# ScalarE takes both banks of the last tile of three batch pairs, and the last batch is finished, normalised and stored in two pieces

## The chip, the cores and the metric

The kernel runs on one core of one Trainium2 chip. The metric is the device time of one execution in microseconds. Before the change the median of three runs is 2648.74 us (2648.65 to 2649.03).

## The reference

The input is `x` of 8 batches x 1024 nodes x 64 channels and a symmetric 0/1 adjacency `adj` of 1024 x 1024. Four graph layers follow one another, each as a residual with a layer norm:

```python
x = layernorm(x + L0(x, adj))   # 8-head graph attention, then an output attention
x = layernorm(x + L1(x, adj))   # Chebyshev orders I, A, 2AA-I with per-node weights
x = layernorm(x + L2(x, adj))   # three steps of message passing
x = layernorm(x + L3(x, adj))   # attention over edges, then elu
```

The change lies in the last two thirds of this, above all in L3:

```python
h = input @ W
e = leaky_relu(s_src[:, :, None] + s_dst[:, None, :], 0.2)
attention = softmax(where(adj > 0.5, e, -9e15), axis=2)
h_prime = attention @ h
return elu(h_prime)
```

`layernorm` takes the mean and the variance over the 64 channels of each node.

## The kernel before

The first function, `attention_stream`, computes L0 and its norm; it takes about 1880 us and is not touched. `late_layers` computes L1 to L3 for four pairs of batches (`PAIRS = 4`, a pair has 2 x 8 = 16 tiles of 128 nodes, `TILES = 16`). It is written by hand as a software pipeline: each engine runs one loop over slots, and a period has `SLOTS = 22` slots. In period p the Chebyshev layer of pair p runs, beside it the message passing of pair p-1, and beside that the edge attention of pair p-2. The last pair's passing starts 4 slots and its edge attention 5 slots earlier. What stands in an engine's queue is set by these loops alone; an engine executes its queue in order and waits on semaphores.

The edge attention (`edge_start`, `edge_steps`) handles one tile T per slot. ScalarE makes the leaky scores of a tile (`raise_tile`, L1391), VectorE adds the mask and takes the row maximum (`maximum`, L1222), ScalarE takes the exponential with the row sum (`exponent`, L1397). TensorE then transposes the tile's 8 blocks into two banks of PSUM (`turn_tile`, L1036), four blocks each. Each bank is copied to SBUF: in the first three pairs bank 0 by VectorE (`take_tile`, L1230) and bank 1 by ScalarE (`take_tile`, L1380), in the last pair both by VectorE. Two tiles make a quarter Q: TensorE multiplies it with the values (`mixing`, L1048), ScalarE copies the product (`take_mix`, L1404), TensorE turns it back (`back`, L1056), VectorE divides by the row sums (`take_back`, L1237 and L1240). When the four quarters of a batch U are in, `finish(U)` applies elu: Relu and Exp on ScalarE (L1408, L1410), two sums on VectorE (L1246, L1250). The norm follows in four parts: `centre` (VectorE L1119, L1121) in the same slot, `square` (ScalarE L1300) and `variance` (VectorE L1128, L1130) one slot later, `root` (ScalarE L1306, L1308) and `scale` (VectorE L1136) two slots later. The sync engine then stores the batch (L857).

TensorE's results of 512 columns or less go through four PSUM banks in strict rotation (`thin_bank`: the n-th use takes bank n mod 4 and waits until the use four before has been emptied). The order of the uses around slot 66, where pair 0's last tile T = 15 is transposed, is: tile 15 bank 0, tile 15 bank 1, x of pair 3 in two halves (L922), `back` of quarter 6 (L1056), first order of pair 3 half 0 (L928), `mixing` of quarter 7 (L1048), x of pair 1 for its edge attention in two halves (L1008), first order half 1 (L928), `back` of quarter 7. So `back` of quarter 6 uses the bank that tile 15's bank 0 was in.

The last tiles of pairs 0, 1 and 2 are T = 15, 31 and 47, in slots 66, 88 and 110. In slot 66 VectorE has, in its queue, the last product sum of pair 2 (L1186), the variance of pair 1's third norm, the centring of pair 2's second norm (slot 65), and then the copy of tile 15's bank 0. Where a norm starts is a table, `norm_from`: batch 7 starts its finish in slot 105 + 7 + 18 = 130 (`FINISH_ODD`), one slot after the last `take_back`.

Of the kernel before, what the change touches and what calls it, by code (L numbers as in the profile page):

```python
# [22 lines left out]
ACT = mybir.ActivationFunctionType  # L23
AX = mybir.AxisListType

P = 128
B = 8
# [4 lines left out]
NT = N // P  # L32
HALF = N // 2
QUARTER = N // 4
PAIRS = B // 2
TPH = NT // 2
# [17 lines left out]
def at(base, index, size):  # L54

    if isinstance(index, int):
        return slice(base + index * size, base + (index + 1) * size)
    return bass.ds(index * size + base, size)
# [630 lines left out]
def late_layers(nc, k, x_cur, graph_t, space, out, embedding, weight, bias, value, W1, b1, W2, b2, W, a):  # L689

    SLOTS = 22
    PRODUCTS, PASSING, TILES_FROM, PREPARE = 6, 6, 7, 2
    DH = EMB // 2
    TILES = 2 * NT
# [16 lines left out]
    def edge_start(e):  # L711
        return SLOTS * (e + 2) - (5 if e == PAIRS - 1 else 0)
# [15 lines left out]
        return [(e, slot - edge_start(e) - TILES_FROM) for e in range(PAIRS)  # L728
                if -3 <= slot - edge_start(e) - TILES_FROM <= TILES + 2]

    FINISH_ODD = (20, 20, 20, 18)
    norm_from = {n: (0, n + 2) for n in range(2)}
    norm_from.update({SLOTS * p + SLOTS - 1: (1, p) for p in range(PAIRS)})
    norm_from.update({passing_start(p) + 5 * STEPS - 1: (2, p) for p in range(PAIRS)})
    norm_from.update({edge_start(U // 2) + TILES_FROM + (FINISH_ODD[U // 2] if U % 2 else 10): (3, U) for U in range(B)})
    END = max(norm_from) + 3

    def starting(slot, kind):
# [3 lines left out]
    with ExitStack() as local:  # L742
# [56 lines left out]
        def thin_filled(engine, *job):  # L799
            bank, use = thin_at[job]  # L800
            engine.wait_ge(thin_full[bank], use)
            return thin[:, bank, :], thin_free[bank]

        def thin_taken(engine, *job):
            bank, use = thin_at[job]
            engine.wait_ge(thin_free[bank], use)
# [16 lines left out]
        def quarter_row(Q, g):  # L823
            return space[:, RING + 2 * (Q % 2) + g, :].rearrange("p (t n) -> p t n", t=TPH)

        def norm_places(kind, n, i):
            if kind < 3:
                shape = "p (t b) -> p t b"
                return x_pair(n), [s[:, i % 2, :].rearrange(shape, t=NT) for s in (total, var, std)], \
                    tmp.rearrange("p (t b) c -> p t b c", t=NT)  # L830
            return x_cur[:, :, n, :], [s[:, i % 2, 0:NT] for s in (total, var, std)], attended[:, n % 2]

        @block.sync
        def _(sync):
            sync.dma_start(emb[:, :, :], embedding.rearrange("(t p) d -> p t d", p=P)).then_inc(emb_in, 16)
            sync.dma_start(bias_in[:, :], bias).then_inc(emb_in, 16)
            for order in range(ORDERS):
                for q in (0, C):
                    sync.dma_start(w[q:q + C, order, :].rearrange("p (d o) -> p d o", d=EMB),
                                   weight[:, order].rearrange("d i o -> i d o")).then_inc(w_in, 16)  # L840
            sync.wait_ge(cleared, 3)
            sync.dma_start(b2r[:, :], b2.unsqueeze(0).broadcast_to([P, C])).then_inc(mp_in, 16)
            sync.dma_start(b2c[:, :], b2.unsqueeze(1)).then_inc(mp_in, 16)
            sync.dma_start(wn1[:, 0:2 * C], W1).then_inc(mp_in, 16)
            sync.dma_start(wn2[0:C, C:P], W2).then_inc(mp_in, 16)
            sync.dma_start(wn2[C:P, 0:C], W2).then_inc(mp_in, 16)
            for q in range(2):
                sync.dma_start(wn1[:, at(2 * C, q, C)], W1[:, 0:C]).then_inc(mp_in, 16)
                sync.dma_start(b1c[at(0, q, C), :], b1.unsqueeze(1)).then_inc(mp_in, 16)
            sync.dma_start(value_row[:, :, :], value.unsqueeze(1).broadcast_to([1, 3, C])).then_inc(mp_in, 16)  # L850
            for q in range(2):
                sync.dma_start(w2[at(0, q, C), at(0, q, C)], W).then_inc(edge_in, 16)
                sync.dma_start(a4[at(0, q, C), q:q + 1], a[0:C, :]).then_inc(edge_in, 16)
                sync.dma_start(a4[at(0, q, C), 2 + q:3 + q], a[C:P, :]).then_inc(edge_in, 16)
            for b in range(B):
                sync.wait_ge(normed[3], b + 1)
                sync.dma_start(out[b].rearrange("(t p) c -> p t c", p=P), x_cur[:, :, b, :]).then_inc(stored, 16)  # L857
            sync.wait_ge(stored, 16 * B)

        @block.tensor  # L860
        def _(pe):
# [245 lines left out]
        def _(dve):  # L1107
# [117 lines left out]
            def take_tile(T, g):  # L1225
                Q = T // 2
                bank, free = thin_filled(dve, "tile", T, g)
                if T % 2 == 0 and Q >= 2:
                    thin_filled(dve, "mix", Q - 2)
                dve.tensor_copy(quarter_row(Q, g)[:, :, at(0, T % 2, P)],  # L1230
                                bank.rearrange("p (t n) -> p t n", t=TPH)).then_inc(free, 1)
# [8 lines left out]
                dve.tensor_tensor(attended[:, U % 2, own, :], bank[:, 0:P].rearrange("p (t c) -> p t c", t=2),  # L1240
                                  row_inv[:, U % 4, own].unsqueeze(2).broadcast_to([P, 2, C]), ALU.mult).then_inc(free, 1)

            def finish(U):
                thin_taken(dve, "back", TPH * (U + 1) - 1)
                dve.wait_ge(elu_in, U + 1)
                dve.scalar_tensor_tensor(out=elu[:, :, :], in0=attended[:, U % 2], scalar=0.0, in1=elu[:, :, :],  # L1246
                                         op0=ALU.max, op1=ALU.add).then_inc(elu_sum, 1)
                dve.wait_ge(elu_sum, U + 1)
                place = x_cur[:, :, U, :]
                dve.scalar_tensor_tensor(out=place, in0=elu[:, :, :], scalar=-1.0, in1=place,  # L1250
                                         op0=ALU.add, op1=ALU.add).then_inc(x_sum, 1)
                dve.wait_ge(x_sum, U + 1)

            for slot in range(END):
                period, s = divmod(slot, SLOTS)
# [7 lines left out]
                    take_score_weights()  # L1263
                for e, j in edge_steps(slot):
                    if 0 <= j < TILES:
                        take_tile(TILES * e + j, 0)
                        if e == PAIRS - 1:
                            take_tile(TILES * e + j, 1)
                if c is not None and s >= PRODUCTS:
# [25 lines left out]
        def _(act):  # L1295
# [76 lines left out]
                act.activation(dst[:, 1, :], banks.rearrange("p h n -> p (h n)"), ACT.Copy).then_inc(free, 1)  # L1372
                wide_taken(act, "dst", 2 * e + 1)

            def take_tile(T):
                Q = T // 2
                bank, free = thin_filled(act, "tile", T, 1)
                if T % 2 == 0 and Q >= 2:
                    thin_filled(act, "mix", Q - 2)
                act.activation(quarter_row(Q, 1)[:, :, at(0, T % 2, P)],  # L1380
                               bank.rearrange("p (t n) -> p t n", t=TPH), ACT.Copy).then_inc(free, 1)

            def raise_tile(T):
# [19 lines left out]
                bank, free = thin_filled(act, "mix", Q)  # L1403
                act.activation(mixed[:, Q % 2, :], bank[:, 0:QUARTER], ACT.Copy).then_inc(free, 1)  # L1404

            def finish(U):
                thin_taken(act, "back", TPH * (U + 1) - 1)
                act.activation(elu[:, :, :], attended[:, U % 2], ACT.Relu, scale=-1.0).then_inc(negative, 1)  # L1408
                act.wait_ge(negative, U + 1)
                act.activation(elu[:, :, :], elu[:, :, :], ACT.Exp, scale=-1.0).then_inc(elu_in, 1)  # L1410

            for slot in range(END):
                period, s = divmod(slot, SLOTS)
# [7 lines left out]
                        exponent(TILES * e + j + 1)  # L1421
                for e, j in edge_steps(slot):
                    if e < PAIRS - 1 and 0 <= j < TILES:
                        take_tile(TILES * e + j)
                if prepared is not None and stage == 0:
                    take_edge_x(prepared)
                if prepared is not None and stage == 1:
# [112 lines left out]
```

## Time and profile before

| | |
|---|---|
| median of three runs | 2648.74 us |
| profiled execution | 2649.41 us |
| its span | 2647.6 us |
| mean granted TensorE clock | 0.983 of full speed |
| TensorE matmul busy | 2544.5 us (96%) |
| VectorE busy | 2066.3 us (78%) |
| ScalarE busy | 1680.7 us (63%) |
| GpSimd busy | 1170.4 us (44%) |

The times of the rows further down count from the start of the span. The profiled execution took 0.67 us more than the median, so a difference that is worked out from its rows is set against 2649.41 first. TensorE's busy share is an average over the whole span: it is near 100% in most of it and much lower in the last 75 us, where only the last pair's edge attention is left. The clock is given in parts of full speed, which is 2.4 GHz; 0.50 is the lower of its two levels, 1.2 GHz, and a figure between is a mean over both.

### The profile page before, as it was taken

The numbers are of one execution on the slowest core, as the hardware profiler recorded it, in microseconds if no ns is written. First come the engines' busy times: TensorE is split into PE (matmuls) and PEld (weight loads), VectorE is DVE, ScalarE is ACT, GpSimd is POOL, SyncE is SP. The second block draws the span as 40 slices with busy tenths as digits, with TensorE's granted clock in tenths as the row PEclk, the third lists the DMA queues.
The fourth block names the chain that finished last, engine by engine and source line by source line (L and its number), as shares of the span: only waits on it lengthen the run. The fifth ranks groups of instructions, "written<-read, shape, count | busy, mean of one in ns | idle before, by whom it ended". The sixth has DMA issues, their size and how long they took to land. (4 is left out here: it accounts for less than half of the span.)

```text
span 2647.6 us, 37278 instructions
## 1 busy us (share of the span) xinstructions
PE 2544.5 (96%) x13307; PEld 1290.0 (49%) x13307; DVE 2066.3 (78%) x3211; ACT 1680.7 (63%) x3052; POOL 1170.4 (44%) x382
## 2 busy tenths in 40 slices
PE   7999999999999999999999999999899999998886
PEld 4545455454545455545454545445434445444454
DVE  6988888898889888888888988987474546457357
ACT  5777777777777777777777777776201144244475
POOL 4555565566556556656555655555410100100100
PEclk8999999999999999999999999999899999999998
DMA  3000000000000000000000000000100000000000
GB/s 108 13 13 10 12 9 9 13 5 13 13 9 9 13 9 9 9 13 13 9 13 13 9 13 11 11 9 1 28 1 1 0 1 1 4 5 5 5 5 13
DMA packets 106635, 30.47 MB, mean 12 GB/s; under 512 B 96150, under 2 KB 97238, under 8 KB 106454
## 3 DMA queue, kind: packets, MB, share of 16 engines
q1 hardware_dynamic: 106454, 28.08, 5.0%
q8 instruction: 111, 1.82, 0.4%
q14 instruction: 70, 0.57, 0.1%
HBM read 25.70 MB, written 2.36 MB: 11 GB/s over the span
## 5 line engine op out<-in xcount | busy, mean ns | idle before, releaser
L681 POOL TENSOR_SCALAR st_floor_l<-st_tiles 128x1024 bf16<-128x1024 f32 x288 | 1045.5, 3630 | 746.4 <-DVE st_tiles L439 746.4
L566 ACT ACTIVATE turned<-st_turn 128x512 f32<-128x512 f32 x1152 | 595.2, 603 | 409.0 <-PE st_turn L339 408.9
L439 DVE TENSOR_TENSOR st_tiles<-st_S,graph 128x1024 f32<-128x1024 f32 x576 | 680.7, 1214 | 195.2 <-PE st_S L329 195.2
L559 ACT ACTIVATE st_tiles<-st_tiles,st_neg_max 128x1024 f32<-128x1024 f32 x576 | 661.4, 1161 | 27.5 <-DVE st_neg_max L452 27.5
L339 PEld LDWEIGHTS st_turn<-ident,st_tiles 128*128 128x128 f32 x4608 | 493.6, 141 | 255.8 <-issue 151.7
L339 PE MATMUL st_turn<-ident,st_tiles 128*128 128x128 f32 x4608 | 578.4, 279 | 4.2 <-ACT st_tiles L559 3.8
L329 PE MATMUL st_S<-st_x_t,st_q 64*128 64x512 f32 x2048 | 512.3, 619 | 5.0 <-DVE st_tiles L439 3.6
L362 PE MATMUL st_mix<-turned,x_cur 128*64 128x512 f32 x2048 | 492.9, 602 | 0.0
L452 DVE CUSTOM_DVE_ANT_0 st_tiles<-st_tiles,st_floor_l 128x1024 f32<-128x1024 f32 x288 | 351.7, 1221 | 0.0
L452 DVE CUSTOM_DVE_ANT_0 st_tiles<-st_tiles,st_floor_e 128x1024 f32<-128x1024 f32 x288 | 351.3, 1220 | 0.0
L362 PEld LDWEIGHTS st_mix<-turned,x_cur 128*64 128x64 f32 x2048 | 129.4, 136 | 318.8 <-issue 318.5
L329 PEld LDWEIGHTS st_S<-st_x_t,st_q 64*128 64x128 f32 x2048 | 177.8, 187 | 171.8 <-issue 149.6
L1186 DVE SCALAR_TENSOR_TENSOR x_cur<-la_wide,la_emb,x_cur 128x128 f32<-128x128 f32 x512 | 178.7, 350 | 106.1 <-PE la_wide L960 89.9
L444 DVE TENSOR_SCALAR st_floor_e<-st_tiles 128x1024 bf16<-128x1024 f32 x288 | 199.1, 691 | 7.5
L960 PE MATMUL la_wide<-la_w,la_order 64*128 64x512 f32 x768 | 181.0, 605 | 3.4 <-DVE x_cur L1186 2.8
L978 PE MATMUL la_thin<-turned,la_v 128*128 128x512 f32 x384 | 173.7, 606 | 2.0 <-DVE la_v L1201 2.0
L1484 POOL COPY la_odd<-graph 64x512 f32<-64x512 f32 x16 | 13.5, 841 | 300.7 <-ACT graph L1352 300.3
L1340 ACT ACTIVATE la_even<-la_thin 64x512 f32<-64x512 f32 x24 | 14.2, 590 | 174.8 <-PE la_thin L978 174.8
L559 ACT ACTIVATION_READ_ACCUMULATOR st_tiles<-st_tiles,st_neg_max 128x1 f32 x576 | 120.2, 209 | 0.0
L978 PEld LDWEIGHTS la_thin<-turned,la_v 128*128 128x128 f32 x384 | 72.4, 194 | 96.7 <-issue 93.0
L960 PEld LDWEIGHTS la_wide<-la_w,la_order 64*128 64x128 f32 x768 | 69.3, 186 | 90.9 <-issue 77.6
L1468 POOL COPY la_v<-x_cur 128x1024 f32<-128x1024 f32 x4 | 4.1, 1036 | 236.2 <-DVE x_cur L1136 236.2
(173 smaller groups left out, 2106.7 us busy)
## 6 DMA issues: line engine op xcount, KB each, us to landing
st_scale<-st_scratch SPq DMA_DIRECT2D x128, 128.0 KB, 3.2
graph<-in_adj SPq DMA_DIRECT2D x8, 512.0 KB, 7.8
x_cur<-in_x SPq DMA_DIRECT2D x8, 256.0 KB, 4.8
out<-x_cur SPq DMA_DIRECT2D x8, 256.0 KB, 2.6
la_w<-in_L_gnn_weight SPq DMA_DIRECT2D x6, 256.0 KB, 4.4
st_scratch<-st_row_inv SPq DMA_DIRECT2D x64, 4.0 KB
st_head_w<-in_L_gnn_Wh SPq DMA_DIRECT2D x2, 256.0 KB, 4.0
st_out_w<-in_L_gnn_W_out SPq DMA_DIRECT2D x1, 256.0 KB, 10.0
```

The source lines that it names most:

```text
L329: last = pe.matmul(S[:, side, at(0, half, HALF)], own, x_t[rows, batch(u) % 2, at(0, half, HALF)], start=True, stop=True)
L339: last = pe.transpose(bank[:, at(0, j, P)], tiles[:, t % RING, at(0, g * TPH + j, P)], k["ident"][:, :])
L362: last = pe.matmul(mix[half * C:(half + 1) * C, :], value, weights_t[:, u % 2, m, at(0, half, HALF)], start=m == 0, stop=m == NT - 1)
L439: dve.tensor_tensor(tiles[:, t % RING, :], S[:, slot, :], k["graph"][:, i, :], ALU.mult).then_inc(taken[slot], 1)
L444: dve.tensor_scalar(floor_e[:, p % 2, :], tiles[:, early(p) % RING, :], 0.0, NEG_HEADS, ALU.is_equal, ALU.mult).then_inc(floor_e_in, 1)
L452: dve.tensor_tensor_reduce(tiles[:, t % RING, :], tiles[:, t % RING, :], floor[:, p % 2, :], -1.0, BIG, ALU.add, ALU.min, neg_max[:, u % 4 ...
L559: act.activation(tiles[:, t % RING, :], tiles[:, t % RING, :], ACT.Exp, bias=neg_max[:, u % 4, i:i + 1], scale=-1.0, accum_out=row_sum[:, ...
L566: act.activation(weights_t[:, u % 2, g * TPH:(g + 1) * TPH, at(0, i, P)], bank.rearrange("p (t n) -> p t n", t=TPH), ACT.Copy).then_inc(fr ...
L681: pool.tensor_scalar(floor_l[:, p % 2, :], tiles[:, late(p) % RING, :], 0.0, NEG_HEADS, ALU.is_equal, ALU.mult).then_inc(floor_l_in, 1)
L960: last = pe.matmul(bank[:, q, :], orders[order][rows, at(0, t, P)], w[rows, order, at(0, d_half, HALF)], start=order == 0, stop=order == O ...
L978: last = pe.matmul(bank, v[:, m, 0:P], graph_t[:, m, at(0, half, HALF)], start=m == 0, stop=m == NT - 1)
L1186: last = dve.scalar_tensor_tensor(out=acc, in0=banks[:, :, at(0, j, C)], scalar=emb[:, t, d:d + 1], in1=acc, op0=ALU.mult, op1=ALU.add)
```

## The change

Three edits are made in `late_layers`.

- In the first three pairs ScalarE copies both banks of the pair's last tile (T = 15, 31, 47), and VectorE neither. The other 15 tiles of a pair, and the last pair, stay as they were.
- The last batch is finished in two pieces: node tiles 0 to 5 (its first three quarters) and node tiles 6 and 7 (its last quarter). Each piece has its own Relu, Exp, sums, norm and store. The first piece starts in slot 112 + 15 = 127, the slot of `back` of quarter 30, and the second in slot 112 + 17 = 129, the slot of `back` of quarter 31, directly behind `take_back`. Before, the one finish started in slot 130.
- The store of the last batch becomes one of 6 tiles (192 KB) and one of 2 tiles (64 KB).

```diff
-    FINISH_ODD = (20, 20, 20, 18)
+    FINISH_ODD = (20, 20, 20, 17)
...
-    norm_from.update({edge_start(U // 2) + TILES_FROM + (FINISH_ODD[U // 2] if U % 2 else 10): (3, U) for U in range(B)})
+    pieces = [(U, 0, NT) for U in range(B - 1)] + [(B - 1, 0, NT - 2), (B - 1, NT - 2, NT)]
+    norm_from.update({edge_start(U // 2) + TILES_FROM + (15 if end < NT else FINISH_ODD[U // 2] if U % 2 else 10): (3, n)
+                      for n, (U, _, end) in enumerate(pieces)})
...
-            return x_cur[:, :, n, :], [s[:, i % 2, 0:NT] for s in (total, var, std)], attended[:, n % 2]
+            U, first, end = pieces[n]
+            return x_cur[:, first:end, U, :], [s[:, i % 2, first:end] for s in (total, var, std)], attended[:, U % 2, first:end]
...
-            for b in range(B):
-                sync.wait_ge(normed[3], b + 1)
-                sync.dma_start(out[b].rearrange("(t p) c -> p t c", p=P), x_cur[:, :, b, :]).then_inc(stored, 16)
-            sync.wait_ge(stored, 16 * B)
+            for n, (b, first, end) in enumerate(pieces):
+                sync.wait_ge(normed[3], n + 1)
+                sync.dma_start(out[b].rearrange("(t p) c -> p t c", p=P)[:, first:end], x_cur[:, first:end, b, :]).then_inc(stored, 16)
+            sync.wait_ge(stored, 16 * len(pieces))
...
-            def finish(U):
-                thin_taken(dve, "back", TPH * (U + 1) - 1)
-                dve.wait_ge(elu_in, U + 1)
-                dve.scalar_tensor_tensor(out=elu[:, :, :], in0=attended[:, U % 2], scalar=0.0, in1=elu[:, :, :],
+            def finish(n):
+                U, first, end = pieces[n]
+                own = slice(first, end)
+                thin_taken(dve, "back", TPH * U + end // 2 - 1)
+                dve.wait_ge(elu_in, n + 1)
+                dve.scalar_tensor_tensor(out=elu[:, own, :], in0=attended[:, U % 2, own], scalar=0.0, in1=elu[:, own, :],
...
-                        take_tile(TILES * e + j, 0)
+                        if e == PAIRS - 1 or j < TILES - 1:
+                            take_tile(TILES * e + j, 0)
...
-            def take_tile(T):
+            def take_tile(T, g):
...
-                        take_tile(TILES * e + j)
+                        if j == TILES - 1:
+                            take_tile(TILES * e + j, 0)
+                        take_tile(TILES * e + j, 1)
```

ScalarE's queue around slots 66 and 67 before. `turned<-la_thin` is the copy of a bank of a transposed tile, `la_order<-la_thin 128x512 x2` the copy of pair 3's transposed x, `la_tmp<-x_cur` the square of pair 2's second norm, the two `la_std` rows a root.

```order
L1380 ACTIVATE turned<-la_thin 128x4x128
L1324 ACTIVATE la_order<-la_thin 128x512 x2
L1300 ACTIVATE la_tmp<-x_cur 128x1024
L1306 ACTIVATE la_std<-la_var 128x16
L1308 ACTIVATE la_std<-la_std 128x16
L1328 ACTIVATE la_order<-la_thin 128x512
```

The same place of ScalarE's queue in the changed kernel, whose lines are 6 higher:

```order
L1386 ACTIVATE turned<-la_thin 128x4x128 x2
L1330 ACTIVATE la_order<-la_thin 128x512 x2
L1306 ACTIVATE la_tmp<-x_cur 128x1024
L1312 ACTIVATE la_std<-la_var 128x16
L1314 ACTIVATE la_std<-la_std 128x16
L1334 ACTIVATE la_order<-la_thin 128x512
```

One copy has become two, and nothing else of ScalarE's queue has moved here. VectorE's queue at the same place before, from the last product sum of pair 2 (L1186) over the variance (`la_var`), the centring (`la_total`, `x_cur<-la_total`) and the bank's copy (L1230) to the scaling of pair 1's third norm (L1136):

```order
L1186 SCALAR_TENSOR_TENSOR x_cur<-la_wide,la_emb,x_cur 128x128 x8
L1128 TENSOR_REDUCE la_var<-la_tmp 128x16
L1130 TENSOR_SCALAR la_var<-la_var 128x16
L1119 TENSOR_REDUCE la_total<-x_cur 128x16
L1121 SCALAR_TENSOR_TENSOR x_cur<-la_total,x_cur 128x8x128
L1230 COPY turned<-la_thin 128x4x128
L1136 TENSOR_TENSOR x_cur<-x_cur,la_std 128x8x128
```

And in the changed kernel, whose lines are 3 higher:

```order
L1189 SCALAR_TENSOR_TENSOR x_cur<-la_wide,la_emb,x_cur 128x128 x8
L1131 TENSOR_REDUCE la_var<-la_tmp 128x16
L1133 TENSOR_SCALAR la_var<-la_var 128x16
L1122 TENSOR_REDUCE la_total<-x_cur 128x16
L1124 SCALAR_TENSOR_TENSOR x_cur<-la_total,x_cur 128x8x128
L1139 TENSOR_TENSOR x_cur<-x_cur,la_std 128x8x128
```

The copy of the bank is gone from between the centring and the scaling. The end of ScalarE's queue before, from the last two copies of a product (L1404, quarters 30 and 31) over Relu and Exp (L1408, L1410) and the square (L1300) to the root:

```order
L1404 ACTIVATE graph<-la_thin 128x256 x2
L1408 ACTIVATE graph<-graph 128x512
L1410 ACTIVATE graph<-graph 128x512
L1300 ACTIVATE graph<-x_cur 128x512
L1306 ACTIVATE la_std<-la_var 128x8
L1308 ACTIVATE la_std<-la_std 128x8
```

And in the changed kernel:

```order
L1410 ACTIVATE graph<-la_thin 128x256
L1416 ACTIVATE graph<-graph 128x384
L1418 ACTIVATE graph<-graph 128x384
L1306 ACTIVATE graph<-x_cur 128x384
L1410 ACTIVATE graph<-la_thin 128x256
L1312 ACTIVATE la_std<-la_var 128x6
L1314 ACTIVATE la_std<-la_std 128x6
L1416 ACTIVATE graph<-graph 128x128
L1418 ACTIVATE graph<-graph 128x128
L1306 ACTIVATE graph<-x_cur 128x128
L1312 ACTIVATE la_std<-la_var 128x2
L1314 ACTIVATE la_std<-la_std 128x2
```

The copy of quarter 31's product now stands behind the Relu, the Exp and the square of the first piece. On VectorE the reciprocal and the division of quarter 31 stand behind the scaling of the first piece in the same way.

## Rows read from the trace of the kernel before

**Rows 1.** Waits from 2120 to 2648 us: who waited for whom, us, times, longest.
```profile
PE la_thin L1056 <- DVE turned L1230: 5.5, 1, 5.5
```

**Rows 2.** Timeline around slot 66: start, duration, engine, line, operation [idle before, releaser].
```profile
2262.32 1.04 PE L922 MATMUL la_thin<-ident,x_cur 128*128 128x128 f32 x8
2262.52 0.60 ACT L1380 ACTIVATE turned<-la_thin 128x512 f32<-128x512 f32 x1 [0.28 <-PE la_thin L1036]
...
2268.07 0.68 DVE L1230 COPY turned<-la_thin 128x512 f32<-128x512 f32 x1
...
2268.90 1.08 PE L1056 MATMUL la_thin<-dups,graph 128*128 128x64 f32 x4 [5.55 <-DVE turned L1230]
...
2269.63 1.23 DVE L1136 TENSOR_TENSOR x_cur<-x_cur,la_std 128x1024 f32<-128x1024 f32 x1 [0.87 <-ACT la_std L1308]
...
2279.86 1.09 PE L1008 MATMUL la_thin<-ident,x_cur 128*128 128x128 f32 x8
```

**Rows 3.** The chain that ended last, slots 66 to 68: start, us, what.
```profile
2269.99 8.06 PE la_thin L928 x16
2278.05 1.88 PE la_thin L1048 x16
...
2280.95 6.87 PE la_thin L928 x16
2287.82 0.39 PE la_thin L1056 x4
```

**Rows 4.** Windows: stretch, length, busy time by engine, granted clock (PEclk), DMA.
```profile
2268.90:2272.20 3.30, 3.30 (x7) 2.00 (x8) 2.54 (x4) 0.66 (x3) 0.00 (x0) 0.51 0.02 5
2272.20:2288.00 15.80, 15.80 (x58) 7.66 (x57) 1.65 (x4) 2.53 (x7) 4.31 (x5) 1.00 0.00 0
```

**Rows 5.** Windows behind slot 67 and from the last pair's second tile on.
```profile
2288.00:2440.00 152.00, 149.41 (x701) 76.67 (x701) 91.99 (x211) 67.93 (x112) 9.09 (x9) 1.00 0.02 4
...
2578.00:2630.00 52.00, 37.31 (x245) 26.26 (x245) 44.06 (x85) 37.42 (x59) 0.00 (x0) 0.84 0.05 11
```

**Rows 6.** Timeline around slot 88.
```profile
2446.22 3.62 PE L1048 MATMUL la_thin<-turned,graph 128*64 128x256 f32 x16 [5.91 <-DVE turned L1230]
...
2450.09 1.23 DVE L1136 TENSOR_TENSOR x_cur<-x_cur,la_std 128x1024 f32<-128x1024 f32 x1
...
2453.49 1.97 PE L969 MATMUL la_thin<-ident,la_v 128*128 128x128 f32 x8 [2.62 <-POOL la_v L1472]
```

**Rows 7.** Timeline around slot 110.
```profile
2573.81 0.58 ACT L1380 ACTIVATE turned<-la_thin 128x512 f32<-128x512 f32 x1
...
2574.29 1.01 ACT L1372 ACTIVATE graph<-la_wide 128x1024 f32<-128x1024 f32 x1
...
2577.67 1.09 PE L1036 MATMUL la_thin<-ident,turned 128*128 128x128 f32 x8 [1.02 <-ACT turned L1397]
```

**Rows 8.** Timeline of the last 14 us.
```profile
2633.61 0.15 DVE L1237 RECIPROCAL la_row_inv<-la_row_sum 128x2 f32<-128x2 f32 x1
2633.80 0.29 DVE L1240 TENSOR_TENSOR graph<-la_thin,la_row_inv 128x128 f32<-128x128 f32 x1
...
2636.05 0.38 ACT L1404 ACTIVATE graph<-la_thin 128x256 f32<-128x256 f32 x1 [3.78 <-PE la_thin L1048]
...
2637.25 0.29 DVE L1240 TENSOR_TENSOR graph<-la_thin,la_row_inv 128x128 f32<-128x128 f32 x1 [3.09 <-PE la_thin L1056]
2637.58 0.63 ACT L1408 ACTIVATE graph<-graph 128x512 f32<-128x512 f32 x1 [1.14 <-DVE graph L1240]
...
2641.87 0.63 ACT L1300 ACTIVATE graph<-x_cur 128x512 f32<-128x512 f32 x1 [3.00 <-DVE x_cur L1121]
...
2643.93 0.69 DVE L1136 TENSOR_TENSOR x_cur<-x_cur,la_std 128x512 f32<-128x512 f32 x1 [0.52 <-ACT la_std L1308]
```

**Rows 9.** DMA issues: size, count, KB each, median us to landing.
```profile
out<-x_cur SPq DMA_DIRECT2D x8, 256.0 KB, 2.6
...
la_emb<-in_L_gnn_embedding SPq DMA_DIRECT2D x1, 64.0 KB, 2.2
```

More of the change, by code:

```diff
@@ L1241, in take_back @@
                                   row_inv[:, U % 4, own].unsqueeze(2).broadcast_to([P, 2, C]), ALU.mult).then_inc(free, 1)
-            def finish(U):
-                thin_taken(dve, "back", TPH * (U + 1) - 1)
-                dve.wait_ge(elu_in, U + 1)
-                dve.scalar_tensor_tensor(out=elu[:, :, :], in0=attended[:, U % 2], scalar=0.0, in1=elu[:, :, :],
+            def finish(n):
[4 more added lines that the diff above has]
+                dve.scalar_tensor_tensor(out=elu[:, own, :], in0=attended[:, U % 2, own], scalar=0.0, in1=elu[:, own, :],
                                          op0=ALU.max, op1=ALU.add).then_inc(elu_sum, 1)
-                dve.wait_ge(elu_sum, U + 1)
-                place = x_cur[:, :, U, :]
-                dve.scalar_tensor_tensor(out=place, in0=elu[:, :, :], scalar=-1.0, in1=place,
+                dve.wait_ge(elu_sum, n + 1)
+                place = x_cur[:, own, U, :]
+                dve.scalar_tensor_tensor(out=place, in0=elu[:, own, :], scalar=-1.0, in1=place,
                                          op0=ALU.add, op1=ALU.add).then_inc(x_sum, 1)
-                dve.wait_ge(x_sum, U + 1)
+                dve.wait_ge(x_sum, n + 1)
             for slot in range(END):
@@ L1373, in take_destinations @@
                 wide_taken(act, "dst", 2 * e + 1)
-            def take_tile(T):
+            def take_tile(T, g):
                 Q = T // 2
-                bank, free = thin_filled(act, "tile", T, 1)
+                bank, free = thin_filled(act, "tile", T, g)
                 if T % 2 == 0 and Q >= 2:
                     thin_filled(act, "mix", Q - 2)
-                act.activation(quarter_row(Q, 1)[:, :, at(0, T % 2, P)],
+                act.activation(quarter_row(Q, g)[:, :, at(0, T % 2, P)],
                                bank.rearrange("p (t n) -> p t n", t=TPH), ACT.Copy).then_inc(free, 1)
@@ L1404, in take_mix, with finish @@
                 act.activation(mixed[:, Q % 2, :], bank[:, 0:QUARTER], ACT.Copy).then_inc(free, 1)
[L1406 to L1410, printed above, removed]
+            def finish(n):
+                U, first, end = pieces[n]
+                own = slice(first, end)
+                thin_taken(act, "back", TPH * U + end // 2 - 1)
+                act.activation(elu[:, own, :], attended[:, U % 2, own], ACT.Relu, scale=-1.0).then_inc(negative, 1)
+                act.wait_ge(negative, n + 1)
+                act.activation(elu[:, own, :], elu[:, own, :], ACT.Exp, scale=-1.0).then_inc(elu_in, 1)
             for slot in range(END):
```

## The prediction

> **What bounds the kernel now.** I read the shares of the page first: TensorE is busy 96% of the span, so nearly everywhere a copy that changes engine is worth nothing, and only the places count where TensorE waits. The change touches four places after 2260 us, so I went to the waits of that part and looked for the line that the change takes from VectorE, L1230. In [rows 1] one single wait on it costs TensorE 5.5 us. The timeline shows where [rows 2]: TensorE has turned pair 3's x by 2263.36, and its next job, `back` of quarter 6, uses the bank that tile 15's bank 0 was in. ScalarE has emptied bank 1 by 2263.12, but VectorE empties bank 0 only at 2268.07 to 2268.75, since the copy stands in its queue behind a product sum, a variance and a centring. The chain that ended last runs through that copy and then stays on TensorE [rows 3]: from 2268.9 to 2288 TensorE is busy without a gap [rows 4], and from 2288 to 2440 it is busy 149.4 of 152 us while VectorE is busy 92.0 [rows 5]. So time taken out before 2268.9 should reach 2440 almost whole.
>
> **Place A, slot 66 (tile 15).** Removed: VectorE's copy ahead of the bank. Added: one more copy on ScalarE. ScalarE was idle for 0.28 us before L1380, and behind the copies of pair 3's x its next job, a square, waits for VectorE's centring, which ends at about 2268; the first bank's copy starts when its four transposes are done and the last product copy is over (about 2262.3), the second about 0.5 us later, so both banks are free at about 2263.4. TensorE's `back` then starts at about 2263.40, right behind L922. What follows on TensorE, start to start at full clock: `back` 0.39 and first order 6.87 (as the same two lines take at 2287.82 and 2280.95) and `mixing` 1.88 [rows 3]: 2263.40 + 0.39 + 6.87 + 1.88 = 2272.54 for the start of L1008, which was 2279.86 [rows 2]. Gain 7.3 us: 5.5 us of waiting, and 1.8 us because the wait had lowered the clock: the granted clock is 0.51 from 2268.9 to 2272.2 and 1.00 after it [rows 4], and `back` took 1.08 and the first order 8.06 there.
>
> What is late next? L1008 waits for the scaling L1136 on VectorE, done at 2270.86 [rows 2]. That scaling waits for ScalarE's root, which stands behind the square of VectorE's centring; the removed copy lay beside that square, so the scaling comes no earlier, but 2270.86 is 1.7 us before 2272.54. It does not bind. The copies of pair 3's x come 0.5 us later on ScalarE and delay nothing. Bounds for A: 5.5 us if the clock is low anyway, 7.4 at most.
>
> **Place B, slot 88 (tile 31).** It looks alike, 5.91 us of waiting for the same line, but the work that follows is gated elsewhere [rows 6]. `mixing` of quarter 15 can start at about 2441 instead of 2446.22. The next long work is pair 3's `states` (L969), which waits for GpSimd, that for the scaling L1136 at 2450.09, and that chain goes back over ScalarE and VectorE to the centring; the removed copy lies beside a ScalarE square there too. So L969 stays where it is against its surroundings, and the 5.9 us only move to another gap. Gain nothing; TensorE works less just before L969 (1.97 us, low clock), and a low clock might last a little longer. I take +0.2, from 0 to +0.5.
>
> **Place C, slot 110 (tile 47).** Here ScalarE itself leads: L1380, the destinations L1372, the raise and the exponential of the last pair's first tile, and TensorE waits 1.02 us for that exponential [rows 7]. A second copy in front adds 0.48 us (start of L1380 to start of L1372) to 0.58 (its duration). VectorE's relief is worth nothing, since its next maximum waits for ScalarE. I take +0.5, from 0 (if TensorE's next wait swallows it) to +1.1 (if it is paid twice).
>
> **Place D, the last 14 us.** Sizes: VectorE takes 0.29 us for 128 elements and 0.69 for 512 [rows 8], so 0.555 for 384; ScalarE 0.38 for 256 [rows 8] and 0.60 to 0.63 for 512 [rows 2, 8], so by the line through them about 0.30 for 128 and 0.51 for 384.
> Piece 1 starts when quarter 30 is divided: 2633.80 + 0.29 = 2634.09 [rows 8]. From Relu to the end of the square was 2637.58 to 2642.50, 4.92 us with three operations of ScalarE and four of VectorE. At 384 elements: 4.92 - 3 x 0.11 - 4 x 0.135 = 4.05, so the square ends at 2638.18. The product copy of quarter 31 was at 2636.05 and now stands behind that square: 2.1 us later, until 2638.55. TensorE's `back` is done by 2639.7 even at low clock. VectorE meanwhile does the variance; root and scaling of piece 1 are over at 2638.18 + (2644.62 - 2642.50) - 2 x 0.135 = 2640.03, and the reciprocal and the division behind them end at 2640.45 (0.15 and 0.29 [rows 8]). So the division, which ended at 2637.54, is 2.9 us later, and it is piece 1's own path and not the product copy that sets it.
> Piece 2: from the division's end to the end of the scaling was 7.08 us with three large operations of ScalarE and six of VectorE. At 128 elements: 7.08 - 3 x 0.33 - 6 x 0.40 = 3.69, so the last scaling ends at 2644.14 instead of 2644.62. That is -0.5. If small operations of ScalarE cost as much as 256 elements and 384 as much as 512, it is +0.6; if 128 elements cost half of what 256 do (0.19), it is -0.8.
> A rule speaks against this edit. By the Trainium skill (ScalarE: Activation LUTs, Rules for kernel authors) an activation costs about 0.3 us plus 0.83 ns an element, that is 0.41 us for 128 elements; by that price the tail would come out at about +0.1 instead of -0.5, an estimate from that page. The nearest rows, 0.38 for 256 and 0.63 for 512, lie below it (0.51 and 0.72 by the rule), so the sum goes by the rows.
> The final store shrinks from 256 to 64 KB; landings were 2.6 and 2.2 us at these sizes [rows 9]. I take -0.4, from -0.9 to 0. The store of piece 1 goes out at 2640.1 and is in flight for about 2.6 us, thus over before the second is issued.
>
> **Sum.** -7.3 + 0.2 + 0.5 - 0.5 - 0.4 = -7.5 us. Against the profiled execution's 2649.41 that is 2641.9; this execution lay 0.67 above the median, so against the median 2641.2. The ends of the terms: -7.4 + 0 + 0 - 0.8 - 0.9 = -9.1 and -5.5 + 0.5 + 1.1 + 0.6 + 0 = -3.3, which give 2639.6 and 2645.4. About 0.2%, 5.3 us, is what can be told from no change.
>
> **The rivals.**
> 1. Only the 5.5 us of waiting go and the clock does not come back (it is low behind slot 66 for another reason, or another part runs slow instead). For it: the places after it show clocks that fall after every gap. Against it: L922 ran at full clock up to the gap. Then -5.7 in all, 2643.0. Chance 0.13.
> 2. The gain at A is made and lost again before slot 88, since VectorE's product sums set the pace of pair 3 and not TensorE. For it: the chain before 2268 runs through those sums. Against it: VectorE is busy 92.0 of 152 us there and TensorE 149.4 [rows 5], and all of VectorE's work after 2272 comes from TensorE's. Then only B, C and D are left, -0.2: 2648.5. Chance 0.10.
> 3. Slower: ScalarE's second copy in slot 110 lengthens TensorE's wait before tile 48 from 1.0 to 1.5 us, and in the last pair, where TensorE has gaps anyway, the granted clock then stays low. From 2578 to 2630 TensorE is busy 37.3 of 52 us at 0.84 [rows 5]; at 0.50 throughout this would be 37.3 x 0.84 / 0.50 = 62.7 us of work, 10.7 more than the stretch has. That gives -7.5 + 10.7, 2651.9. It decides from a price of 7.5 us on, which is nearly a low clock in all of it. Against it: the clock was 0.84 with gaps of 1 to 3 us already. Chance 0.02.
> 4. The rule's price for small activations, or another small miss of D: -6.9, 2641.8, within the forecast's own range.
>
> **How the numbers follow.** The forecast (with 4) has 0.75; it lies between 2639.6 and 2643.4. Rival 1 reaches from 2642.3 to 2645.4, so half of it still counts as faster by over 0.2% (below 2643.4), as does some of what lies between. The range from 2639.4 to 2645.0 holds the forecast and most of rival 1. Faster by over 0.2%: 0.80; within 0.2%: 0.17, from the rest of rival 1 and rival 2; slower: 0.03.
>
> **What would show it.** A is right if the timeline has `back` of quarter 6 within 0.5 us of the end of L922 at about 2263.4, L1008 at about 2272.5 and a granted clock near 1.00 all the way; everything until slot 88 is then 7.3 us earlier. B is right if L969 still waits for GpSimd, now for longer, and starts 7.3 us earlier and no more. C is right if the exponential of tile 48 is only about 6.6 us earlier. D is right if the product copy of quarter 31 comes right behind a 384-element square and the last scaling is 0.5 us nearer. The forecast fails if L1008 waits for the scaling L1136, or if slot 88's centring is not about 7 us earlier.

## The result, and the profile after

The changed kernel takes 2642.07 us (median of 18 runs), the kernel before 2648.89 us (18 runs): a ratio of 0.9974, 95% interval 0.9967 to 0.9981, so 6.8 us less, between 5.0 and 8.7. The forecast was 7.5 us less and 2641.2 us, range 2639.4 to 2645.0.

The profiled execution of the changed kernel takes 2641.13 us with a span of 2639.3; before it was 2649.41 and 2647.6. That is 8.3 us less by either measure. The medians differ by less because single runs of either kernel scatter over 5 to 7 us.

The busy times of the page after (busy us, share of the span, instructions):

```profile
span 2639.3 us, 37292 instructions
PE 2542.3 (96%) x13307; PEld 1289.6 (49%) x13307; DVE 2065.3 (78%) x3215; ACT 1682.6 (64%) x3060; POOL 1170.4 (44%) x382
```

TensorE does the same 13307 matmuls in 2.2 us less busy time and in a span 8.3 us shorter, and VectorE and ScalarE are as busy as before to within 2 us. So the gain is waiting that went away, and some clock. The table by engine cannot show where; the timelines do. Lines of the changed kernel stand 3 higher on TensorE and VectorE and 6 higher on ScalarE (L1056 is L1059, L1380 is L1386).

Slot 66 in the timeline after, the rows that answer to [rows 2]:

```profile
2261.84 1.07 ACT L1386 ACTIVATE turned<-la_thin 128x512 f32<-128x512 f32 x2
2262.03 1.04 PE L925 MATMUL la_thin<-ident,x_cur 128*128 128x128 f32 x8
2262.90 0.56 PE L1059 MATMUL la_thin<-dups,graph 128*128 128x64 f32 x4
2263.29 7.08 PE L931 MATMUL la_thin<-turned,x_cur 128*128 128x512 f32 x16
...
2269.34 1.23 DVE L1139 TENSOR_TENSOR x_cur<-x_cur,la_std 128x1024 f32<-128x1024 f32 x1 [1.47 <-ACT la_std L1314]
...
2272.19 1.09 PE L1011 MATMUL la_thin<-ident,x_cur 128*128 128x128 f32 x8
```

ScalarE copies both banks in one go, `back` of quarter 6 (L1059) follows the transposes of pair 3's x without a gap and takes 0.56 us where it took 1.08, and the first order takes 7.08 instead of 8.27. The scaling L1139 ends at 2270.57, 1.6 us before it is needed at 2272.19. The window that answers to [rows 4] shows the clock and TensorE's full occupation:

```profile
2262.90:2272.10 9.20, 9.20 (x38) 4.36 (x36) 7.48 (x13) 3.13 (x8) 0.00 (x0) 1.00 0.01 2
```

The chain that ended last has moved with it. Before, it came to slot 66 over VectorE's sums, the norm and L1230 (start, us, what):

```profile
2268.15 0.61 DVE turned L1230
```

After, from 2255.86 to 2280 it stays on TensorE:

```profile
2255.86 0.65 PE la_thin L1039 x4
...
2262.19 0.87 PE la_thin L925 x8
2263.06 0.39 PE la_thin L1059 x4
```

Slot 88 after (beside [rows 6]):

```profile
2433.22 1.95 PE L1051 MATMUL la_thin<-turned,graph 128*64 128x256 f32 x16 [0.57 <-ACT turned L1386]
...
2440.60 1.97 PE L1011 MATMUL la_thin<-ident,x_cur 128*128 128x128 f32 x8 [5.44 <-DVE x_cur L1139]
...
2445.81 1.97 PE L972 MATMUL la_thin<-ident,la_v 128*128 128x128 f32 x8 [3.25 <-POOL la_v L1482]
```

Here the reader sees a wait that moves and is not removed. `mixing` (L1051) no longer waits 5.91 us for a bank; 5.44 us of waiting now stand in front of L1011, which needs VectorE's scaling, and L972 waits 3.25 us for GpSimd instead of 2.62. L972 starts 7.68 us earlier than L969 did, as L1011 had at slot 66 (7.67); 0.3 us of this come from work upstream of slot 66 that no edit touches.

Slot 110 after (beside [rows 7]), from the transposes of tile 47 on:

```profile
2564.92 1.09 PE L1039 MATMUL la_thin<-ident,turned 128*128 128x128 f32 x8
...
2566.70 1.07 ACT L1386 ACTIVATE turned<-la_thin 128x512 f32<-128x512 f32 x2
...
2567.66 1.03 ACT L1378 ACTIVATE graph<-la_wide 128x1024 f32<-128x1024 f32 x1
...
2571.06 1.09 PE L1039 MATMUL la_thin<-ident,turned 128*128 128x128 f32 x8 [1.02 <-ACT turned L1403]
```

Tile 47's transposes before:

```profile
2572.10 1.09 PE L1036 MATMUL la_thin<-ident,turned 128*128 128x128 f32 x8
```

From the start of the tile copy to the start of the destinations' copy ScalarE needs 0.96 us instead of 0.48. From the start of tile 47's transposes to those of tile 48 it is 6.14 us instead of 5.57: 0.57 lost.

The end after (beside [rows 8]):

```profile
2626.92 0.29 DVE L1243 TENSOR_TENSOR graph<-la_thin,la_row_inv 128x128 f32<-128x128 f32 x1
2627.25 0.52 ACT L1416 ACTIVATE graph<-graph 128x384 f32<-128x384 f32 x1 [1.85 <-DVE graph L1243]
...
2630.79 0.52 ACT L1306 ACTIVATE graph<-x_cur 128x384 f32<-128x384 f32 x1 [2.46 <-DVE x_cur L1124]
2631.22 0.36 ACT L1410 ACTIVATE graph<-la_thin 128x256 f32<-128x256 f32 x1
...
2632.62 0.56 DVE L1139 TENSOR_TENSOR x_cur<-x_cur,la_std 128x384 f32<-128x384 f32 x1 [0.51 <-ACT la_std L1314]
...
2633.28 0.29 DVE L1243 TENSOR_TENSOR graph<-la_thin,la_row_inv 128x128 f32<-128x128 f32 x1
2633.61 0.31 ACT L1416 ACTIVATE graph<-graph 128x128 f32<-128x128 f32 x1 [1.03 <-DVE graph L1243]
...
2636.99 0.29 DVE L1139 TENSOR_TENSOR x_cur<-x_cur,la_std 128x128 f32<-128x128 f32 x1 [0.51 <-ACT la_std L1314]
```

From the end of quarter 30's division to the end of the last scaling it is 2627.21 to 2637.28, 10.07 us; before it was 2634.09 to 2644.62, 10.53. From there to the end of the span it is 2.02 us, before 2.98.

The ledger of the two traces, after against before: -0.29 upstream of slot 66, -7.38 at slot 66 (from the start of pair 3's transposes, L922, to that of pair 1's, L1008: 10.16 us instead of 17.54), +0.49 between there and tile 47's transposes, +0.57 at slot 110, -0.27 in the last pair up to quarter 30's division, -0.46 in the two pieces, -0.96 in the landing of the last store. Together -8.30, the difference of the spans.

### The profile page after: what moved, and what is told of

Its sections match the earlier page's. It is cut to its first block and busy times, and to the rows that moved or that the text cites. A ratio compares the mean times of both kernels' runs of the same rounds, so it can differ in the third digit from the quotient of the medians.

```text
span 2639.3 us, 37292 instructions
## 1 busy us (share of the span) xinstructions
PE 2542.3 (96%) x13307; PEld 1289.6 (49%) x13307; DVE 2065.3 (78%) x3215; ACT 1682.6 (64%) x3060; POOL 1170.4 (44%) x382
```

## The experiments

Each kernel was timed beside the kernel before. Ratios are to the kernel before, with 95% intervals. Beside them stand local times of the profiled execution, from one instruction to another, since these repeat within a few hundredths where no clock change falls into them.

**The changed kernel once more.**

> The changed kernel once more, beside the three that take its edits apart. By the theory (the bank of tile 15 was freed late) it stands 6.5 to 8 us below the kernel before, and its span 8 us below. If the gain were a matter of one lucky profile, its span here would differ from 2639.3 by more than 2 us.

2643.16 us, ratio 0.9977 (0.9968 to 0.9986), span 2639.7. From L922 to L1008 (L925 and L1011 here), start to start, which brackets slot 66, it is 10.16 us as in the first profile of the change, against 17.54 before.

**Tile 15 alone.** The condition in both places is narrowed to pair 0, and the tail is as before:

```diff
-                        take_tile(TILES * e + j, 0)
+                        if e == PAIRS - 1 or j < TILES - 1 or e not in (0,):
+                            take_tile(TILES * e + j, 0)
...
-                        take_tile(TILES * e + j)
+                        if j == TILES - 1 and e in (0,):
+                            take_tile(TILES * e + j, 0)
+                        take_tile(TILES * e + j, 1)
```

> The kernel before, and only tile 15 (the last tile of pair 0) has both its banks copied by ScalarE. Theory: this alone carries the gain at slot 66, span 7.4 us shorter (5.5 of waiting, 1.8 to 1.9 of clock), time about 2641.5. Rival 1 (clock does not come back): 5.5 us shorter. Rival 2 (gain lost again before slot 88): no more than 1 us shorter.

2640.93 us, ratio 0.9967 (0.9955 to 0.9980), span 2638.5. The bracket is again 10.16 us against 17.54: 7.38 gained at slot 66 by this edit alone, all that the changed kernel gains there. Its TensorE timeline there:

```profile
2262.57 1.04 PE L922 MATMUL la_thin<-ident,x_cur 128*128 128x128 f32 x8
2263.44 0.56 PE L1056 MATMUL la_thin<-dups,graph 128*128 128x64 f32 x4
2263.83 7.09 PE L928 MATMUL la_thin<-turned,x_cur 128*128 128x512 f32 x16
...
2272.73 1.09 PE L1008 MATMUL la_thin<-ident,x_cur 128*128 128x128 f32 x8
```

Rivals 1 and 2 of the prediction fall: clock and wait both come back, and tile 47's transposes in slot 110 are still 6.91 us nearer to L922 than before. The span fell by 9.1, more than the 7.4 expected; the repeat below says where.

**Tiles 31 and 47 alone.** The same edit with `(1, 2)` for `(0,)`.

> The kernel before, and only tiles 31 and 47 have both banks copied by ScalarE. Theory: L969 still waits for GpSimd, so the 5.9 us at tile 31 only move; a few tenths are lost to a low clock and 0.5 us to ScalarE at tile 47: time 0.5 to 1.0 us longer, span the same way. The rival, that the waits at tiles 15 and 31 are of one kind and each is worth its length, has it 5 to 6 us shorter.

2651.68 us, ratio 1.0008 (0.9999 to 1.0017): about the same or a little slower, and not 5 us faster. The span of its profile is 2650.3, 2.7 us longer. In its trace the two waits of slot 88 look as in the changed kernel (TensorE's timeline):

```profile
2449.95 1.97 PE L1008 MATMUL la_thin<-ident,x_cur 128*128 128x128 f32 x8 [5.44 <-DVE x_cur L1136]
2455.16 1.97 PE L969 MATMUL la_thin<-ident,la_v 128*128 128x128 f32 x8 [3.24 <-POOL la_v L1475]
```

Against before, 0.4 us is lost by the next ScalarE copies after slot 88, 0.3 on the way to slot 110 and 0.48 there, 1.2 together. Another 1.7 us lie ahead of the edit, 0.9 upstream of slot 66 and 0.8 at slot 66, where this kernel is as before, and 0.2 came back in the last pair. The wait for L1230 is the same 5.55 us there, but the clock stays low for longer:

```profile
2269.77 1.09 PE L1056 MATMUL la_thin<-dups,graph 128*128 128x64 f32 x4 [5.55 <-DVE turned L1230]
...
2281.52 1.09 PE L1008 MATMUL la_thin<-ident,x_cur 128*128 128x128 f32 x8
```

That is 11.75 us where the kernel before took 10.96. Two waits of nearly equal length on the same line (5.5 and 5.9 us) are worth 7.4 us and nothing.

**The two pieces alone.** `pieces`, `FINISH_ODD`, `finish`, the norm places and the store as in the change, and the tile copies as before.

> The kernel before, and only the last batch's finish, norm and store in two pieces. Theory: the last scaling 0.5 us earlier from the division of quarter 30 on, and the last store's landing 1.0 us shorter as in the changed kernel: span 1.4 us shorter. If the shorter landing was chance, 0.5 to 0.9 us. The rule of 0.3 us plus 0.83 ns an element on ScalarE would make it 1.0 or less.

2647.99 us, ratio 0.9995 (0.9986 to 1.0003), which the timing alone cannot tell from no change. In the trace the part is clear, because everything up to quarter 30's division stands within 0.03 us of before (2633.78 against 2633.80): the last scaling ends at 2644.14 instead of 2644.62, the span at 2646.2 instead of 2647.6. So 0.48 in the pieces and 0.92 in the landing, 1.4 as expected.

**VectorE keeps the copy, in another place.** The kernel before with

```diff
-                        take_tile(TILES * e + j, 0)
+                        if (e, j) != (0, TILES - 1):
+                            take_tile(TILES * e + j, 0)
...
+                if (0, TILES - 2) in edge_steps(slot):
+                    take_tile(TILES - 1, 0)
                 if slot - 2 in norm_from:
                     scale(*norm_from[slot - 2])
```

> The kernel before, with one line moved: VectorE still copies bank 0 of tile 15, but directly behind the last product sum of slot 65, ahead of that slot's variance and centring. Theory (the place in VectorE's queue made the wait, not the engine): `back` of quarter 6 starts at about 2265 instead of 2268.9, right behind the copy (product sums until 2264.4, copy 0.68); the clock may still fall. The centring comes 0.7 us later, and with it the scaling L1136, which ends at about 2271.6 and still does not bind. Span 4 to 5.5 us shorter. If it were ScalarE's speed that mattered, nothing would change.

2644.55 us, ratio 0.9978 (0.9969 to 0.9986), span 2640.1. Around slot 66:

```profile
2260.70 3.05 DVE L1186 SCALAR_TENSOR_TENSOR x_cur<-la_wide,la_emb,x_cur 128x128 f32<-128x128 f32 x8
2261.63 1.04 PE L922 MATMUL la_thin<-ident,x_cur 128*128 128x128 f32 x8
...
2263.66 0.68 DVE L1230 COPY turned<-la_thin 128x512 f32<-128x512 f32 x1
...
2264.49 0.63 PE L1056 MATMUL la_thin<-dups,graph 128*128 128x64 f32 x4 [1.83 <-DVE turned L1230]
2264.96 7.08 PE L928 MATMUL la_thin<-turned,x_cur 128*128 128x512 f32 x16
...
2273.85 1.09 PE L1008 MATMUL la_thin<-ident,x_cur 128*128 128x128 f32 x8
```

`back` starts 2.86 us after L922 instead of 6.58, and the granted clock is 1.00 behind the gap of 1.8 us, so L1008 comes 12.22 us after L922 instead of 17.54: 5.3 us gained with the copy on the same engine. The place in VectorE's queue made the wait. Moving the copy to ScalarE gains 2 us more because VectorE is still busy with product sums (L1186) until 2263.75. The span fell by 7.5 us, more than the 4 to 5.5 expected: 0.7 us lie upstream of slot 66, and 1.5 between slots 66 and 110, where L969 ran at full clock.

**The clock by itself.** The kernel before with 32 transposes (`EXTRA`) put into the gap, behind `turn_x` of pair 3; they write the bank of x's second half once it is emptied, and nothing reads them:

```diff
+                    if c == PAIRS - 1:
+                        thin_taken(pe, "x", c, 1)
+                        spare = thin[:, thin_at["x", c, 1][0], :]
+                        for n in range(EXTRA):
+                            pe.transpose(spare[:, at(0, n % TPH, P)], x_tile(c, n % NT), k["ident"][:, :])
```

> The kernel before, with 32 extra transposes on TensorE in the gap of slot 66, behind the transposes of pair 3's x; they go into a bank that has just been emptied, and nobody reads them. They keep TensorE busy about 3.5 us from 2264.1 on, and the wait for VectorE's copy stays. Theory (1.8 us of the gain at slot 66 is the clock): `back` still starts at 2268.9 but takes 0.6 instead of 1.1 and the first order 7.0 instead of 8.3; span 1.8 us shorter. If the clock is low there for another reason, no change.

2647.65 us, ratio 0.9992 (0.9984 to 1.0001): not told from no change by timing, and its profiled execution had already lost 3.1 us by 2111 us, ahead of the edit. The local times speak:

```profile
2265.41 1.04 PE L923 MATMUL la_thin<-ident,x_cur 128*128 128x128 f32 x8
...
2267.24 3.71 PE L1098 MATMUL la_thin<-ident,x_cur 128*128 128x128 f32 x32 [0.80 <-ACT la_order L1330]
...
2271.99 0.63 PE L1057 MATMUL la_thin<-dups,graph 128*128 128x64 f32 x4 [1.04 <-DVE turned L1236]
2272.46 7.08 PE L929 MATMUL la_thin<-turned,x_cur 128*128 128x512 f32 x16
...
2281.36 1.09 PE L1009 MATMUL la_thin<-ident,x_cur 128*128 128x128 f32 x8
```

`back` starts 6.58 us after the x transposes as before, so the wait is whole. From `back` to L1009 it takes 9.37 us instead of 10.96. With nothing but useless work in the gap, 1.6 us come back, and they are kept to the end: this profile is 3.1 us behind at L922 and 1.4 at the end of the span. In the changed kernel the same stretch is 9.29. So of 7.4 us at slot 66, 5.7 are the wait and 1.7 the low clock that the idle gap had caused.

**One store for the last batch.** The changed kernel, but the last batch is stored whole behind both norms:

```diff
-            for n, (b, first, end) in enumerate(pieces):
-                sync.wait_ge(normed[3], n + 1)
+            for b in range(B):
+                sync.wait_ge(normed[3], b + 1 if b < B - 1 else len(pieces))
...
```

> The changed kernel, but the last batch is stored as a whole, 256 KB, behind both norms. Theory (the landing of 64 KB is 1.0 us shorter than that of 256 KB): last scaling to the end of the span 3.0 us instead of 2.0, all else the same; time 1 us more than the changed kernel. If the store's size does not matter: the same 2.0.

2643.37 us, ratio 0.9975 (0.9966 to 0.9984), span 2642.5. The last scaling ends at 2639.51, 2.99 us before the end of the span, as before the change (2.98). The kernels with the split store have 2.0 to 2.1. The landing of 64 KB is 0.95 us shorter than that of 256 KB, each in runs of 256 bytes (the 64 channels of a node). The time against the changed kernel is within the scatter.

**Tile 15 alone, profiled again.**

> The kernel with only tile 15 on ScalarE, once more. If its 2.5 us of extra gain in the last pair came from that execution's phase of the clock alone, the mixing of quarter 25 takes 2.7 to 3.1 us here and the span is 2 us more than 2638.5; if it belongs to this kernel, it takes 1.95 again.

2641.89 us, ratio 0.9970 (0.9960 to 0.9981), span 2639.7. The bracket around slot 66 is 10.16 us again. But the first execution had the mixing of quarter 25 at full speed (1.95 us), and this one has not:

```profile
2575.63 3.14 PE L1048 MATMUL la_thin<-turned,graph 128*64 128x256 f32 x16
```

The 12.5 us from tile 48's transposes on, in the first execution and then in this one (length, busy by engine, granted clock 1.00 and 0.86):

```profile
2571.01:2583.50 12.49, 9.16 (x76) 7.13 (x78) 10.35 (x22) 11.61 (x18) 0.00 (x0) 1.00 0.01 2
```

```profile
2569.56:2582.00 12.44, 9.11 (x61) 6.82 (x62) 10.13 (x22) 9.96 (x15) 0.00 (x0) 0.86 0.01 2
```

From tile 48's transposes to quarter 30's division the first execution took 2.5 us less than this one, which is within 0.01 us of before. This one gained at slot 88 instead. L1008 and L969 there, in the first execution and then in this one:

```profile
2442.72 1.24 PE L1008 MATMUL la_thin<-ident,x_cur 128*128 128x128 f32 x8
2446.37 1.92 PE L969 MATMUL la_thin<-ident,la_v 128*128 128x128 f32 x8 [2.41 <-POOL la_v L1475]
```

```profile
2443.05 1.97 PE L1008 MATMUL la_thin<-ident,x_cur 128*128 128x128 f32 x8
2446.71 1.10 PE L969 MATMUL la_thin<-ident,la_v 128*128 128x128 f32 x8 [1.69 <-POOL la_v L1475]
```

With L969 at full clock, tile 47's transposes come 1.8 us sooner behind slot 66 than in the first execution. So one and the same kernel is given the high clock in different places from execution to execution, worth 1.8 us here and 2.5 there, and the span came out 1.2 us longer where 2 were expected. No edit explains these.

**The kernel before, profiled again.**

> The kernel before, profiled once more. If the clock in the last pair is a matter of each execution's phase, the mixing of quarter 25 need not take 3.12 us again; if it belongs to the kernel, it does. Span within 1 us of 2647.6 in the second case.

Ratio 0.9999 (0.9990 to 1.0008), span 2647.8, and the mixing of quarter 25 took 3.10 us, as in the first profile (3.12). That would speak for a property of the kernel; the two profiles of the kernel with tile 15 alone show that the same kernel can differ there. With two profiles of each the question of how often stays open.

**Tile 15 and the two pieces**, without tiles 31 and 47 (the changed kernel with the condition `e in (0,)`).

> The changed kernel with tiles 31 and 47 as before, and nothing reordered: tile 15 on ScalarE and the last batch in two pieces. Theory (parts add up): division of quarter 30 to last scaling 10.1 us as in the changed kernel, landing 2.1; against the kernel with the interleaved pieces it is 1.9 us longer, and against the changed kernel 0.9 us shorter, plus up to 2.5 us if the granted clock in the last pair stays at 1.00 as it did where tile 47 was not delayed and slot 66 had no gap.

2640.84 us, ratio 0.9969 (0.9956 to 0.9981), span 2638.5. Quarter 30's division ends at 2626.33 and the last scaling at 2636.41: 10.08 us, as in the changed kernel. The span is 0.8 us below that of the changed kernel, as expected (0.9), but that is luck. This profile is 1.15 us later at slot 66 and 0.3 slower in the last pair; it is 1.76 us faster between slots 66 and 110, where L972 ran at full clock, and 0.57 at tile 47, the only part that the narrower condition is shown to save.

**Pieces interleaved.** That kernel, and on ScalarE quarter 31's product copy goes ahead of the first piece's square and the second piece's Relu and Exp ahead of the first piece's root; on VectorE quarter 31 is divided right behind the first piece's centring, and the second piece's sums and centring go ahead of the first piece's scaling:

```diff
+                if starting(slot - 1, 3) == B - 1:
+                    take_mix(QUARTERS * PAIRS - 1)
                 if slot - 1 in norm_from:
                     square(*norm_from[slot - 1])
+                if starting(slot, 3) == B:
+                    finish(B)
                 if slot - 2 in norm_from:
                     root(*norm_from[slot - 2])
...
+                if starting(slot, 3) == B:
+                    finish(B)
+                    centre(*norm_from[slot])
                 if slot - 2 in norm_from:
                     scale(*norm_from[slot - 2])
...
+                if starting(slot, 3) == B - 1:
+                    take_back(QUARTERS * PAIRS - 1)
...
```

> The changed kernel with tiles 31 and 47 as before (only tile 15 has both banks on ScalarE), and with the last two pieces interleaved: ScalarE copies quarter 31's product ahead of the first piece's square and does the second piece's Relu and Exp ahead of the first piece's root; VectorE divides quarter 31 right behind the first piece's centring and does the second piece's sums and centring ahead of the first piece's scaling. Theory: division of quarter 30 to last scaling about 8.2 us instead of 10.1, tile 47's copy saves 0.5, tile 31's 0.4: span about 2.8 us below the changed kernel's, about 2636.5. If the first piece's path still sets the end, only the 0.9 us of the tiles.

2637.77 us, ratio 0.9955 (0.9943 to 0.9968), span 2634.5. The end of its timeline:

```profile
2624.39 0.29 DVE L1243 TENSOR_TENSOR graph<-la_thin,la_row_inv 128x128 f32<-128x128 f32 x1
...
2628.34 0.29 DVE L1243 TENSOR_TENSOR graph<-la_thin,la_row_inv 128x128 f32<-128x128 f32 x1
...
2632.12 0.29 DVE L1139 TENSOR_TENSOR x_cur<-x_cur,la_std 128x128 f32<-128x128 f32 x1 [0.50 <-ACT la_std L1319]
```

Quarter 31 is divided 3.95 us after quarter 30, start to start, instead of 6.36, and the last scaling ends 7.73 us after quarter 30's division instead of 10.07 or 10.08: 2.3 us gained, more than the 1.9 expected. Its span is 4.0 us below that of the kernel it was built from; the other 1.7 are 0.9 upstream of slot 66 and 0.8 from the clock, which was lower at slot 88 and higher in the last pair. This is the fastest kernel of the study; its median is 12 us below before. In its profile 2.5 us of the difference to before are the high clock in the last pair, which cannot be put to its account.

## Why the prediction was right, and where it was off

- **What bounds, and where the gain comes from.** The four local places carry nearly the whole ledger, and the work from slot 66 to slot 88 carried slot 66's gain on whole, as the two busy shares in [rows 5] said.
- **Place A: -7.3, measured -7.38** (and -7.38 in the kernel that has this edit alone). L1011 starts at 2272.19, forecast 2272.54 with an upstream shift of 0.29. That this is so close is partly luck, since two small misses cancel: `back` started 0.2 us earlier than forecast (0.87 us behind L922's start, not 1.08), and from there to L1011 it took 9.29 us, not 9.14. The division into 5.5 of wait and 1.8 of clock was tested apart: 5.7 and 1.6 to 1.7.
- **Place B: +0.2, measured +0.28** on the first copies after slot 88, inside its range of 0 to 0.5; the wait moved as described. But another +0.21 came between slot 88 and slot 110 that no term had, and it is not shown that either is the price of tile 31's copy. From L1008 of slot 66 to tile 47's transposes the kernel before takes 292.24 us. The changed kernel took 292.73 and 292.74, and 294.12 in the form with one store; but the kernels that leave tile 31 alone and have tile 15 as in the change took 292.71, 292.72, 290.92 and 290.97. Two of these four lose the same 0.5 us without the edit, and two gain 1.3. So the number of the term was met, its cause stays open, and the clock's scatter between executions is larger than the term.
- **Place C: +0.5, measured +0.57** here and +0.48 in the kernel with tiles 31 and 47.
- **The last pair: nothing, measured -0.27.** No term had it; it lies between tile 48's transposes and quarter 30's division, and is small beside the 2.5 us by which two executions of one kernel differ there.
- **Place D, the pieces: -0.5, measured -0.46 and -0.48.** The division of quarter 31 ends 6.36 us after that of quarter 30, as worked out, with the first piece's own path as the limit. The sizes held: 0.52 us for 384 elements and 0.31 for 128 on ScalarE, 0.56 and 0.29 on VectorE. By the Trainium skill (ScalarE: Activation LUTs, Rules for kernel authors) they would be 0.62 and 0.41, an estimate, but that rule is stated for an activation whose bias is a [128,1] pointer, one value read for each partition. The Relu, Exp and square here have no such bias, so the prediction applied it to operations that it is not for. Here the measurement decides.
- **The store: -0.4, measured -0.96.** This is the term that was mis-sized, and it lies just beyond its own bound of -0.9. It was taken from the median landings of two different transfers [rows 9], a 64 KB load (2.2 us) and the 256 KB stores (2.6), and the load did not stand for a store. The trace before has no 64 KB store; the trace after has one, and it landed in 1.6 us, 1.0 less than the large ones:

```profile
out<-x_cur SPq DMA_DIRECT2D x1, 64.0 KB, 1.6
```

- **Sum: -7.5, measured -8.3 in the profiles** and -6.8 (5.0 to 8.7) in the timings. Of the 0.8 by which the profile differs, 0.56 are the store and 0.29 the work upstream; the -0.27 of the last pair and the +0.29 that place B and the way to slot 110 cost beyond their term cancel by luck.
- **Rivals 1, 2 and 3** are refuted by the traces: clock 1.00 over slot 66, the gain still there at slot 110, and in the last pair the clock of the like stretch in [rows 5], 0.84:

```profile
2571.39:2623.39 52.00, 37.51 (x247) 26.76 (x247) 44.42 (x85) 37.74 (x59) 0.00 (x0) 0.84 0.05 11
```

Rival 4 did not occur.

## What to carry to other kernels

A wait is worth its length only if the work behind it waits for nothing else. For each wait on the line that a change touches, look for the next start on that engine that something else gates: behind slot 66 none bound before slot 88, at slot 88 it was the very next job (L1008, which waits for VectorE's scaling) and then L969, and the same wait was worth 7.4 us and nothing.

Where a bank is freed late, look at the queue of the engine that frees it before giving the copy to another engine: moving one line ahead of a norm in VectorE's own queue gave 5.3 of the 7.4 us. And at the end of a kernel order the two last pieces by what the last one needs, and keep the last store small.

## What the runs showed of the hardware that was not expected

- A wait of TensorE costs more than its length when its clock falls in it: after 5.55 us the clock was low for 3.3 us, at a cost of 1.7 us, and in one profile with the same wait at a cost of 2.5; filling the gap with 3.7 us of useless transposes brought 1.6 us back. After a gap of 1.83 us it had not fallen, but behind gaps of about 1 us in the last pair it was low at the mixing of quarter 25, so the length of one gap does not decide it.
- The clock in the gaps of one and the same kernel differs between executions: L969 took 1.92 or 1.10 us, the mixing of quarter 25 took 3.14 or 1.95. This alone moved a span by up to 2.5 us in one place, more than each of the smaller edits here.
- The landing at the end, from the last instruction to the end of the span, took 2.95 to 3.0 us in every profile with a 256 KB store and 2.0 to 2.1 with a 64 KB store.
